# Moving the last six double blocks of a routed expert layer ahead of four dense pairs, and reordering the loads that feed them

**Profile.** One profiled execution on the slowest core, in us unless ns is written; L12 is line 12 of the kernel. 1 busy time (PEld: TensorE's weight loads), 2 busy tenths in 40 slices (PEclk: granted clock), 3 DMA queues, 4 the chain that ended last, 5 costly groups with the idle time before them and its releaser, 6 DMA issues.

```text
span 484.0 us, 12333 instructions
## 1 busy us (share of the span) xinstructions
PE 426.8 (88%) x4360; PEld 355.3 (73%) x4360; DVE 363.4 (75%) x1305; ACT 226.1 (47%) x526; POOL 194.4 (40%) x231
## 2 busy tenths in 40 slices
PE   7977698999989999999999899989998887994990
PEld 6864687788878889988788788968787654752750
DVE  3698889898988976668989777796785682482694
ACT  4655546676645646454656354635452331310210
POOL 3012304241447602031666553427655626057041
PEclk9999799999999999999999999999999999796897
DMA  7794040404244377632341598943266669874252
GB/s 174 191 261 127 23 130 25 121 24 133 46 142 104 139 153 131 129 103 74 92 110 54 115 205 175 187 120 131 76 115 173 151 190 172 184 196 156 74 206 102
DMA packets 110283, 63.08 MB, mean 130 GB/s; under 512 B 80400, under 2 KB 100240, under 8 KB 110224
## 3 DMA queue, kind: packets, MB, share of 16 engines
q1 hardware_dynamic: 105104, 48.66, 42.5%
q0 software_dynamic: 5120, 13.64, 9.8%
HBM read 24.26 MB, written 27.53 MB: 107 GB/s over the span
## 4 chain that ended last, share of the span: by engine, by line
PE 47%; DVE 25%; issue 12%; ACT 4%; DMA 2%; POOL 2%; another core or an unknown queue 1%; SPq 1%; DVEq 0%; POOLq 0%; ACTq 0%
PE bank L605 11%; PE bank L657 9%; PE bank L594 9%; DVE u_hi L1355 4%; PE rec L619 3%; PE rec L594 2%; PE rec L624 2%; DVE r L1476 2%; DVE u_full L1357 2%; PE rec L741 2%; PE rec L605 2%; DMA raw_w<-hrows 2%; PE bank L898 2%; PE rec L657 2%; PE bank L702 1%
## 5 line engine op out<-in xcount | busy, mean ns | idle before, releaser
L1035 ACT ACTIVATE state<-rec 128x64 f32<-128x64 f32 x128 | 36.7, 286 | 121.4 <-PE rec L624 109.5
L1950 POOL DMA_INDIRECT hrows<-hid_rows,slots_i x52 | 58.7, 1129 | 71.1 <-ACT state L1035 31.1
L1355 DVE SCALAR_TENSOR_TENSOR u_hi<-gt,state 128x64 f16<-128x64 f32 x127 | 43.7, 344 | 47.6 <-ACT state L1035 47.4
L1963 POOL DMA_INDIRECT yg<-yrows,slots_i x52 | 53.1, 1021 | 55.0 <-DVE raw_w L1393 16.2
L619 PE MATMUL rec<-u_hi,a_hi 128*128 128x32 f16 x512 | 47.9, 195 | 11.0 <-DVE u_hi L1355 10.7
L619 PEld LDWEIGHTS rec<-u_hi,a_hi 128*128 128x128 f16 x512 | 36.9, 98 | 19.0 <-DVE u_hi L1355 16.1
L619 PE MATMUL rec<-u_hi,a_lo 128*128 128x32 f16 x512 | 47.5, 194 | 0.0
L624 PE MATMUL rec<-u_lo,a_hi 128*128 128x32 f16 x512 | 36.5, 195 | 3.5 <-DVE u_lo L1360 2.2
L1893 POOL TENSOR_TENSOR hs_lo<-hs,hs_hi 128x512 f16<-128x512 f32 x14 | 16.3, 1161 | 55.0 <-ACT hs_hi L1245 54.0
L594 PE MATMUL bank<-xn_hi,sh_hi 128*128 128x256 f16 x128 | 34.9, 273 | 2.1 <-issue 1.2
L1357 DVE SCALAR_TENSOR_TENSOR u_full<-gt,state 128x64 f32<-128x64 f32 x127 | 36.7, 289 | 0.0
(11 more groups left out here) (311 smaller groups left out, 1393.4 us busy)
## 6 DMA issues: line engine op xcount, KB each, us to landing
yrows<-squares_w SPq DMA_DIRECT2D x20, 256.0 KB
yrows<-squares_sh SPq DMA_DIRECT2D x18, 256.0 KB, 2.7
x_sb<-in_x_dram SPq DMA_DIRECT2D x16, 256.0 KB, 3.6
c_sb<-in_ctx_dram SPq DMA_DIRECT2D x64, 64.0 KB
xr_sb<-in_x_dram SPq DMA_DIRECT2D x16, 256.0 KB
hrows<-zeros SPq DMA_DIRECT2D x4, 1024.0 KB, 5.9
raw_w<-in_L_ffn_w_dram SPq DMA_DIRECT2D x8, 256.0 KB, 5.0
out_dram<-raw_w SPq DMA_DIRECT2D x8, 256.0 KB
```

The source lines that it names most:

```text
L1035: act.activation(step_of(state[i % 2], t), step_of(rec[i % 2], t), ACT.Tanh, scale=1.0 / PSCALE).then_inc(st_ready, 1)
L1355: dve.scalar_tensor_tensor(out=u_hi[p][:, :, :], in0=gate, scalar=1.0, in1=old, op0=ALU.add, op1=ALU.mult).then_inc(uh_ready, 1)
L1950: pool.indirect_dma_start(hrows[q % 2], bass.IndirectOffsetOnAxis(ap=slots_i[q][:, at:at + 1], axis=0), hid_rows[t % 6][:, s, :, :].rearra ...
L1963: pool.indirect_dma_start(yg[t % FETCHED][:, s, pick, :], None, yrows[q % 2][0:blocks_of(q) * P, :], bass.IndirectOffsetOnAxis(ap=slots_i[ ...
```

**Old kernel.**

| what | value |
|---|---|
| median of 3 runs | 485.19 us (484.63 to 485.98) |
| the profiled execution | 485.72 us |
| its span in the profile | 484.0 us |
| TensorE busy | 426.8 us (88%) |
| VectorE busy | 363.4 us (75%) |
| ScalarE busy | 226.1 us (47%) |
| GpSimd busy | 194.4 us (40%) |
| DMA, mean over the span | 130 GB/s |

**Computes.**

```python
x = x + tanh(g_xattn) * recurrence(layernorm(x), ctx)      # 128 steps, state 32 x 256
fx = layernorm(x).reshape(S, C)
shared_out = swiglu(fx @ w_shared_in) @ w_shared_out
probs = softmax(fx @ w_gate + gate_bias)
top_val, top_idx = top_k(probs, 2)
wdense = zeros(S, 8).at[arange(S)[:, None], top_idx].add(top_val)
hid = swiglu(fx @ w1_shared)
for e in range(8):
    routed_out += wdense[:, e:e + 1] * (hid @ w2[e])
x = x + tanh(g_ffn) * (shared_out + routed_out)
```

**Change tried.** It changes the places of double blocks 36 to 41 (from iteration 17, slots 0 to 2, to iteration 16, slots 6 and 7, and iteration 17, slots 0 and 1). Pairs 4 to 7 of tile 14 move from iteration 16 to iteration 17. The first four loads of the last group move from the head of iteration 16 on the sync queue to behind the load of double block 33. Tile 11 is combined in slot 6 of iteration 17 instead of slot 7.

```diff
-              + [(17, slot) for slot in (0, 0, 1, 1, 2, 2)])
+              + [(16, 6), (16, 6), (16, 7), (17, 0), (17, 0), (17, 1)])
...
-                   (17, 2): (9,), (17, 3): (10,), (17, 7): (11, 12)}
+                   (17, 2): (9,), (17, 3): (10,), (17, 6): (11,), (17, 7): (12,)}
...
 # the sync queue
-                if i == TILES:
-                    for n in range(RING):
-                        turn_rows(LATE + n)
...
                         if n + RING < min(duos_before(duo_chunk(n)[0] + 1), LATE):
                             turn_rows(n + RING)
+                        if n == LATE - RING - 1:
+                            for late in range(RING):
+                                turn_rows(LATE + late)
...
 # TensorE: the waits of a double block
-                    elif (i, slot) == (TILES + 1, 0):
-                        if n % 2:
-                            pe.wait_ge(lg_ready, first.n(TILES - 1))
-                        else:
-                            pe.wait_ge(pair_used[3], first.nth(TILES - 2))
+                    elif (i, slot) == (TILES, 6) and n % 2 == 0:
+                        pe.wait_ge(pair_used[3], first.nth(TILES - 2))
+                    elif (i, slot) == (TILES + 1, 0) and n % 2:
+                        pe.wait_ge(lg_ready, first.n(TILES - 1))
...
 # TensorE: slot 0 and slot 1
+                if e == TILES - 2:
+                    pe.wait_ge(x1_ready, TILES)
+                    pair(4, e)
+                    pe.wait_ge(pair_used[0], k.nth(e))
+                    pair(5, e)
...
                 duos_at(i, 1)
+                if e == TILES - 2:
+                    pe.wait_ge(pair_used[1], k.nth(e))
+                    pair(6, e)
+                    pe.wait_ge(pair_used[2], k.nth(e))
+                    pair(7, e)
...
 # TensorE: slot 6
-                if d == TILES - 2:
-                    pe.wait_ge(x1_ready, k.n(c))
-                    pair(4, d)
-                    pe.wait_ge(pair_used[0], k.nth(d))
-                    pair(5, d)
+                duos_at(i, 6)
...
                     if c >= TILES - 2:
-                        pe.wait_ge(y_ready, evacuated(i, 5))
+                        pe.wait_ge(y_ready, evacuated(i, 6))
...
 # TensorE: slot 7
-                if d == TILES - 2:
-                    pe.wait_ge(pair_used[1], k.nth(d))
-                    pair(6, d)
-                    pe.wait_ge(pair_used[2], k.nth(d))
-                    pair(7, d)
+                duos_at(i, 7)
...
 # ScalarE: slot 0 of iteration 17, and slot 6 of iteration 16
+                if i == TILES + 1:
+                    y_evacuated(TILES, 7)
...
+                if i == TILES:
+                    y_evacuated(i, 6)
```

**Estimate beforehand.** The prediction took TensorE as the pacing engine of the last 80 us. Its terms, +2.5 - 1.76 - 1.0 - 0.5 = -0.8 us against 485.19 us, gave 484.4 us, range 480.5 to 489.0.

**Outcome.** The edit cost 1.2% of the run time.

| | before | changed |
|---|---|---|
| median of 10 runs | 485.27 us | 491.70 us |
| ratio, 95% interval | | 1.0125 (1.0101 to 1.0150) |
| the profiled execution | 485.72 us | 489.38 us |
| its span | 484.0 us | 487.6 us |

The changed kernel is slower by 1.25%, 6.1 us (the two medians are 6.4 us apart). The two profiled executions already differ before they reach the change: the first gather of iteration 16 stands at 399.81 us before and at 398.01 us after, although nothing was changed ahead of it. Counted from that gather, the span before ends 84.2 us later (484.0 - 399.81) and the changed one 89.6 us later (487.6 - 398.01): 5.4 us of loss, all of it behind that gather.

The account below looks back on a forecast made before the run.

Parts of the forecast that it names:

- A new wait of 3.3 us for pair 3 of tile 14: TensorE before the moved 36th double block: it must wait until VectorE has used up pair 3, some 3.3 us.
- The late loads delay the gathers of tiles 7 to 10 by 4 us: Four moved loads ahead of block 30's store: later third-group stores, so the 16 gathers begin about 4 us later.
- 2.5 us for wait and later gathers together, and nothing for the new order, because the matmuls are only permuted: TensorE around the gathers: the starved stretch may hide most of the new wait, 2.5 us charged; matmul sum unchanged.
- 3.26 us of gains: The forecast's three savings: 1.76 us from the tail, 1.0 us from the last gathers, 0.5 us from the first starved stretch.
- The tail gives 1.76 us back by combining tile 11 earlier: VectorE's tail: combining tile 11 leaves the last place, two operation pairs of 0.88 us, 1.76 us less.
- The last gathers end sooner, worth 1 us: Last eight gathers: end sooner, so the unexplained 2.23 us before the last pair is added shrinks by about 1 us.
- 0.5 us from the first stretch in which gathers starve the other engines: First starved stretch: taking the late loads out of it may give another 0.5 us.
- The way to a slower kernel: Wait of 3.3 us and gather delay of 4 us add up, tail returns 2.8 us: about 489.7 us; slower given 0.33.

**Why the prediction was wrong.**

The prediction said 484.4 us, no change that counts, with 480.5 to 489.0 as its range. It came out at 491.70 us against 485.27. The main cause is the new order of TensorE, the moved double blocks with the four pairs behind them. With this order and the four late loads left in their old place the kernel took 491.50 us, against 485.70 us for the kernel before in the same session (ratio 1.0102, 1.0037 to 1.0166); with the loads alone moved it took 487.12 us (1.0027, 0.9994 to 1.0061). By the traces the new order hands VectorE its inputs later than VectorE can make up. Counted from the first gather of iteration 16, VectorE began the second half of tile 15's hidden product 7.9 us later (64.8 against 56.9), and only 2.5 us of slack lay behind it.

- **A new wait of 3.3 us for pair 3 of tile 14.** Right: 3.19 us. Its side effect was missed: behind the wait the double block took 2.74 us instead of 1.31 us, at a granted clock of 0.50. With pairs 4 and 5 put into the hole the wait fell to 0.60 us and the block ran at full clock, and yet the kernel took 489.18 us, as good as the 489.30 us with the same two pairs just ahead of double blocks 39 and 40.
- **The late loads delay the gathers of tiles 7 to 10 by 4 us.** Right in size: 33.0 us behind the first gather of iteration 16 instead of 27.8 us, 5.1 us later. Alone the delay costs little: about 1.3 us, and possibly nothing.
- **2.5 us for wait and later gathers together, and nothing for the new order, because the matmuls are only permuted.** This is the step that failed. It priced one stretch of TensorE, which it took for the pacing engine of the last 80 us, and assumed that permuting matmuls is free as long as their sum stays. VectorE works through its own order. It stood still 9.26 us until pair 4, now behind two double blocks, one of which waited for a copy that ScalarE made only at 453.83; VectorE added pair 4 at 458.90, 8.3 us later than before counted from the first gather of iteration 16. From there to the end the chain of waits is VectorE's alone. Putting pairs 4 and 5 ahead of these two blocks took the ratio from 1.0125 to 1.0040 (1.0000 to 1.0081). In place of 2.5 us less 3.26 us of gains there stand 6.1 us of loss.
- **The tail gives 1.76 us back by combining tile 11 earlier.** Wrong. It pays only if VectorE has a gap to put that work in. From the add of pair 4 to the end VectorE was busy 23.93 of 25.20 us; before, 24.03 of 28.06 us. There was no gap left, so the same work in another slot moved nothing. That was read from the two traces, not run by itself.
- **The last gathers end sooner, worth 1 us.** Wrong. They began at 465.75 instead of 464.58, released by the store of double block 41, and the copy of that block began at 462.15 instead of 461.32. The hole ahead of the last pair's add (2.23 us in the chain) is gone, but only because VectorE was busy there with overdue work.
- **0.5 us from the first stretch in which gathers starve the other engines, at about 400 to 412 us.** Right for the stretch: from the first gather of iteration 16 to VectorE's resumption it took 11.74 us (398.01 to 409.75) instead of 12.19 us (399.81 to 412.00). Five kernels with the loads moved show 11.7 to 11.9 us, five with the loads in place 12.1 to 12.3 us. That it moved the end is not shown.
- **The way to a slower kernel.** It named the wait and the delay of the gathers adding up, 489.7 us. The size was near, by luck: the delay of the gathers contributes little, and what it still counted on from the tail did not come.

What stays open: with all four pairs in their old places and the loads back, the kernel is still 0.46% (0.17 to 0.74) slower than before. The trace shows VectorE waiting 5.87 us for the hidden product of tile 15, which now stands behind five of the late double blocks instead of two, but no run took that away by itself. How the loss divides between late pairs and waits for copies is not settled either: with double block 37 in a free bank, so that no matmul waits for its copy to free the bank of the routing logits, the ratio was 1.0067 (1.0042 to 1.0092) against 1.0102 (1.0037 to 1.0166), and TensorE still reached those logits only at 449.16 us, since its own matmuls crawled from 443.8 us on.

**What to carry to other kernels.**

Before permuting the work of the pacing engine, look at who consumes each piece, and how full that consumer is from there to the end. VectorE had about 2.9 us of slack in its last 28 us here, and an order that delivers its input 8.3 us later uses up that slack and shows the rest, 5.4 us. Work moved earlier is worth something only if its results are waited for. A hand-over to another engine in a stretch in which that engine's own trace shows a standstill is suspect too: here a copy came 12.4 us after its input was ready, though what such a hand-over costs by itself was not settled.

**What the runs showed of the hardware.**

While GpSimd issued its train of indirect gathers, one every 1.3 us, the other engines slowed or stopped, though nothing in the profile held them. In the kernel before, VectorE waited 11.7 us, as its waits from 430 us on show:

```profile
DVE lg_b L1691 <- remote: 11.7, 1, 11.7
```

TensorE's matmuls came in steps of about 0.7 us (437.87, 438.59, 439.30), where they follow each other by 0.11 us otherwise. That began 10.2 us behind the first of the 16 gathers in the kernel before (427.65 to 437.87). The stretch lasted until about the last gather: VectorE went on at 450.89 in the kernel before, where the last gather began at 447.35, and ScalarE at 453.83 in the changed kernel, where it began at 450.93. Some instructions got through earlier, in the changed kernel a few of VectorE from 448.09 on. Without the 16 gathers of tiles 7 to 10 the kernel before took 475.00 us, ratio 0.9714 (0.9674 to 0.9754), although the DMA engines were busy only 0.43 of the time from 437.60 to 449.60. Whether it is their issue or their transfers that slows the engines, no run separates.

The cause is not shown. The Trainium skill ("Runtime: NRT & Kernel Launch", section "Instruction fetch mechanics") says that each engine's sequencer fetches its instructions by DMA in 16 KiB blocks while it runs. One of the two instruction queues in the DMA table of the kernel before agrees in size (36 packets, 0.59 MB), and engines that stand still with nothing to wait for would fit a late fetch. The packets speak against it. In the kernel before both queues moved one packet each at 428 to 430 us and the next between 458.0 and 458.5 us, none in between. In the same kernel without the 16 gathers both moved one between 446.0 and 446.5 us. VectorE began the hidden product of tile 15 at 456.72 and 444.84, so in both kernels this packet came less than 2 us behind the same place of the work, and no fetch shows as overdue in the standstill.
